# Graph attention on one core: three query tiles to a PSUM bank, and the heads going round the eight banks

**Trace summary.** How to read it: one execution, slowest core, us unless ns; L and a number is a source line. 1 busy time by engine, 2 the same in 40 slices (tenths; PEclk the granted TensorE clock), 3 DMA queues, 4 the chain that set the end, 5 groups by cost and what they waited for, 6 DMA issues and landing times.

```text
span 645.1 us, 21312 instructions
## 1 busy us (share of the span) xinstructions
PE 579.9 (90%) x9526; PEld 484.7 (75%) x9526; DVE 529.8 (82%) x682; ACT 486.3 (75%) x379; POOL 79.3 (12%) x159
## 2 busy tenths in 40 slices
PE   3899969797998998798999999899799889899997
PEld 2566549796998998798999999899698544444443
DVE  4779878999899899979979999989992579995321
ACT  2879999999999999689798999898500368886000
POOL 3533030000000000000003000000000355441000
PEclk9789989799898999899799999899999889999999
DMA  8977551011010030110111110100016000000212
GB/s 299 372 290 288 176 169 68 3 68 67 3 68 34 38 120 15 68 68 3 68 29 42 68 68 4 68 35 37 2 42 223 2 0 2 2 2 1 109 71 82
DMA packets 16383, 51.14 MB, mean 79 GB/s; under 512 B 5152, under 2 KB 5408, under 8 KB 13216
## 3 DMA queue, kind: packets, MB, share of 16 engines
q1 hardware_dynamic: 15904, 49.70, 20.5%
q10 hardware_dynamic: 384, 0.00, 0.0%
HBM read 45.36 MB, written 4.33 MB: 77 GB/s over the span
## 4 chain that ended last, share of the span: by engine, by line
PE 36%; ACT 27%; DVE 27%; issue 6%; DMA 2%; POOL 1%; DVEq 0%; ACTq 0%; POOLq 0%
ACT region L533 26%; PE bank L1100 10%; PE bank L1117 8%; DVE region L839 8%; PE bank L1013 7%; DVE region L831 5%; PE bank L1104 5%; DVE sums L848 3%; DVE vparts L977 2%; DVE region L945 1%; DVE lnst L947 1%; DVE region L957 1%; DMA s1row<-s_rows 1%; PE bank L1168 1%; PE bank L1035 1%
## 5 line engine op out<-in xcount | busy, mean ns | idle before, releaser
L1100 PE MATMUL bank<-vparts,region 128*128 128x132 f16 x4096 | 378.1, 224 | 36.4 <-DVE sums L848 24.8
L1100 PEld LDWEIGHTS bank<-vparts,region 128*128 128x128 fp8e4 x4096 | 372.6, 98 | 39.7 <-issue 39.6
L1104 PE MATMUL bank<-vparts,adjT 128*128 128x66 f16 x4096 | 377.4, 195 | 0.9 <-issue 0.9
L1104 PEld LDWEIGHTS bank<-vparts,adjT 128*128 128x128 fp8e4 x4096 | 369.6, 99 | 1.1 <-issue 1.1
L533 ACT ACTIVATE region<-s1row,sharps 128x2048 fp8e4<-128x2048 f32 x182 | 345.7, 1989 | 21.5 <-DMA s1row<-s_rows 13.6
L839 DVE TENSOR_TENSOR region<-region,adjT 128x2048 uint32<-128x2048 uint32 x64 | 146.4, 2287 | 5.4 <-ACT region L533 4.3
L831 DVE TENSOR_SCALAR region<-s1row,negs 128x2048 uint8<-128x2048 f32 x74 | 93.8, 1279 | 0.0
L848 DVE TENSOR_REDUCE sums<-bank 128x132 f32<-128x264 f32 x128 | 49.5, 423 | 28.2 <-PE bank L1104 28.2
L1117 PE MATMUL bank<-region,adjT 128*128 128x512 f16 x256 | 56.1, 379 | 0.0
L1117 PEld LDWEIGHTS bank<-region,adjT 128*128 128x128 fp8e4 x256 | 25.0, 98 | 30.2
L1168 PE MATMUL bank<-wout,region 128*128 128x512 f16 x192 | 46.4, 394 | 0.0
(11 more groups left out here) (139 smaller groups left out, 507.2 us busy)
## 6 DMA issues: line engine op xcount, KB each, us to landing
region<-in_adj SPq DMA_DIRECT2D x8, 2048.0 KB, 9.4
s1row<-s_rows SPq DMA_DIRECT2D x16, 1024.0 KB, 4.6
s1row<-in_x SPq DMA_DIRECT2D x4, 1024.0 KB, 7.8
region<-in_x SPq DMA_DIRECT2D x4, 1024.0 KB, 10.5
out_x<-s1row SPq DMA_DIRECT2D x16, 256.0 KB, 2.0
region<-in_L_gnn_W_seq SPq DMA_DIRECT2D x1, 1024.0 KB, 5.5
vparts<-in_L_gnn_W_out SPq DMA_DIRECT2D x1, 1024.0 KB, 11.4
vparts<-in_L_gnn_weight SPq DMA_DIRECT2D x1, 1024.0 KB, 5.0
```

Source lines behind the costliest of these rows:

```text
L1100: pe.matmul(bank[b][:, q * HC:(q + 1) * HC], masks[:, j % SLOTS, key, tile], vparts[:, j % 2, key, :], start=key == 0 and q == 0, stop=Fal ...
L1104: ins = pe.matmul(bank[b][:, q * HC + 2 * C:(q + 1) * HC], adjT8[:, key, tile], vparts[:, j % 2, key, 2 * C:HC], start=False, stop=key == ...
```

**Old kernel.**

| | us |
|---|---|
| median of 3 runs | 639.75 (637.56 to 646.25) |
| profiled execution, its own time | 646.92 |
| its span | 645.1 |
| PE busy | 579.9 (90%) |
| VectorE (DVE) busy | 529.8 (82%) |
| ScalarE (ACT) busy | 486.3 (75%) |
| L1100, first matmul of a pair, 4096 times: idle before it | 36.4 |

**Task.**

```python
h = jnp.maximum(_layernorm(x, axis=-1), 0.0)
x = x + _L0_gnn_ref(h, adj, L0_gnn_W_seq, L0_gnn_a1, L0_gnn_a2, L0_gnn_W_out, L0_gnn_b_out)
h = jnp.maximum(_layernorm(x, axis=-1), 0.0)
x = x + _L1_gnn_ref(h, adj, ...)              # quantised layer, not touched here

def _L0_gnn_ref(x, adj, W_seq, a1, a2, W_out, b_out):      # N = 2048, 512 features, H = 16 heads of 32
    seq = (x @ W_seq).reshape(N, H, DH)
    score1 = jnp.einsum('nhd,d->hn', seq, a1)
    score2 = jnp.einsum('nhd,d->hn', seq, a2)
    scores = score1[:, :, None] + score2[:, None, :]
    scores = jax.nn.leaky_relu(scores, negative_slope=ALPHA)     # ALPHA = 0.2
    scores = scores + (1.0 - adj)[None, :, :] * MASK_VAL         # MASK_VAL = -65500
    attn = jax.nn.softmax(scores, axis=-1)
    hidden = jnp.einsum('hij,jhd->ihd', attn, seq).reshape(N, D_IN)
    hidden = hidden @ W_out + b_out
    return jax.nn.elu(hidden)
```

**Patch.** A bank now holds three query tiles (the sixth bank of a head one), so a head takes six banks. Bank b of head h is bank (6 h + b) mod 8; since four heads make 24 banks, three rounds, TensorE's loop body of four heads is kept. The wait of TensorE for `evac_done` keeps its form, but the count starts at 8 with 6 to a head, so a bank waits for the evacuation eight banks earlier. An evacuation reduces three tiles at once, and VectorE makes three in group 2 and three in group 3: two ahead of the mask product and one behind it. The last head is combined in 9 and 7 tiles.

```diff
--- before.py
+++ after.py
@@ -62,8 +62,9 @@
     UG = NT // JG
     SLOTS = 2
     BODY = 4
-    NB = 8
-    QB = NT // NB
+    NB = 6
+    QB = 3
+    FIRST_HALF = 3 * QB
     HB = 8
     LB = 8
     NP = NT // 2
@@ -72,7 +73,7 @@
 
     ACT_FIRST = [2, 2, 2, 3]
     ACT_OF = [[3, 3, 3, 2], [3, 3, 3, 3]]
-    assert N % (4 * P) == 0 and NT == 16 and H % BODY == 0 and NT == NB * QB
+    assert N % (4 * P) == 0 and NT == 16 and H % BODY == 0 and NB * BODY % 8 == 0 and NB == -(-NT // QB)
 
     def act_share(h, g):
         return ACT_OF[h % 2][g] if h else ACT_FIRST[g]
@@ -190,6 +191,13 @@
 
 
         bank = [ctx.enter_context(nc.psum_tensor(f"bank{i}", [P, 512], F32)) for i in range(8)]
+
+        def acc_bank(h, b):
+            return bank[(NB * h + b) % 8]
+
+        def acc_tiles(b):
+            return range(QB * b, min(QB * (b + 1), NT))
+
         bank16 = [b[:].bitcast(F16).rearrange("p (t n) -> p t n", t=8) for b in bank]
 
 
@@ -795,7 +803,7 @@
             scale_factors()
 
 
-            dve.sem_inc(evac_done, NB)
+            dve.sem_inc(evac_done, 8)
 
             def wout_peak():
 
@@ -845,8 +853,9 @@
                     dve.wait_ge(bank_full, h * (NB - 1) + b + 1)
                 else:
                     dve.wait_ge(mask_free, (h + 1) * UG)
-                dve.tensor_reduce(sums[:, h % 2, QB * b:QB * (b + 1)].rearrange("p q a c -> p (q a) c"),
-                                  bank[b][:, 0:QB * HC].rearrange("p (k l c) -> p k c l", k=QB * 2, l=2),
+                tiles = acc_tiles(b)
+                dve.tensor_reduce(sums[:, h % 2, tiles.start:tiles.stop].rearrange("p q a c -> p (q a) c"),
+                                  acc_bank(h, b)[:, 0:len(tiles) * HC].rearrange("p (k l c) -> p k c l", k=len(tiles) * 2, l=2),
                                   AX_X, ALU.add).then_inc(evac_done, 1)
 
             combines = [0]
@@ -857,7 +866,7 @@
                 n = combines[0]
                 count = tiles.stop - tiles.start
                 part = sums[:, h % 2, tiles]
-                dve.wait_ge(evac_done, NB + h * NB + tiles.stop // QB)
+                dve.wait_ge(evac_done, 8 + h * NB + -(-tiles.stop // QB))
                 dve.tensor_tensor(part, part, uvals[:, tiles, h, :].unsqueeze(3).to_broadcast([P, count, 2, C]), ALU.mult
                                   ).then_inc(comb_mul, 1)
                 dve.wait_ge(comb_mul, n)
@@ -909,12 +918,11 @@
                         dve.wait_ge(adjT_lo, NP)
                         dve.wait_ge(adjT_hi, NP)
                     if h and g >= 2:
-                        for b in (4 * g - 8, 4 * g - 7):
+                        for b in (3 * g - 6, 3 * g - 5):
                             evacuate(h - 1, b)
                     adjacency(h, g)
                     if h and g >= 2:
-                        for b in (4 * g - 6, 4 * g - 5):
-                            evacuate(h - 1, b)
+                        evacuate(h - 1, 3 * g - 4)
                     if h and g == 0:
                         stage_values(h, slice(0, NT))
                 if h:
@@ -932,8 +940,8 @@
             for b in range(NB):
                 evacuate(H - 1, b)
                 if b == NB // 2 - 1:
-                    combine(H - 1, slice(0, NT // 2))
-            combine(H - 1, slice(NT // 2, NT))
+                    combine(H - 1, slice(0, FIRST_HALF))
+            combine(H - 1, slice(FIRST_HALF, NT))
 
 
             for t in range(C_STEPS):
@@ -1094,14 +1102,14 @@
                                 pe.wait_ge(evac_done, head * NB + (b + 1))
                             if g == 0 or b == 0:
                                 settled(pe)
-                            for q in range(QB):
-                                tile = slice((b * QB + q) * P, (b * QB + q + 1) * P)
+                            for q, t in enumerate(acc_tiles(b)):
+                                tile = slice(t * P, (t + 1) * P)
                                 for key in range(g * JG, (g + 1) * JG):
-                                    pe.matmul(bank[b][:, q * HC:(q + 1) * HC], masks[:, j % SLOTS, key, tile],
+                                    pe.matmul(acc_bank(j, b)[:, q * HC:(q + 1) * HC], masks[:, j % SLOTS, key, tile],
                                               vparts[:, j % 2, key, :], start=key == 0 and q == 0, stop=False,
                                               skip_group_check=True)
 
-                                    ins = pe.matmul(bank[b][:, q * HC + 2 * C:(q + 1) * HC], adjT8[:, key, tile],
+                                    ins = pe.matmul(acc_bank(j, b)[:, q * HC + 2 * C:(q + 1) * HC], adjT8[:, key, tile],
                                                     vparts[:, j % 2, key, 2 * C:HC], start=False, stop=key == NT - 1,
                                                     skip_group_check=True)
                             if g == UG - 1 and b < NB - 1:
```

**Effect.** Change in run time: -2.7%.

The changed kernel took 624.33 us (median of 4 runs, 623.67 to 625.69) beside 639.2 us for the kernel before; the ratio is 0.9728, 95% interval 0.9673 to 0.9782. Each ratio under the experiments is to the kernel before, timed again beside that run (median 641.2 us, and 638.88 us for the last two runs); two of its executions, 646.57 and 646.69 us, were in a slow state and are left out of the ratios.

What follows compares the result with a forecast made beforehand. VectorE was taken to bound the loop at about 23 us a head against TensorE's 22.5. From 639.75 us, up to 31 us of waits and lost clock came off and 8 us went back: 617 us, range 603 to 632.

Steps and rivals of the forecast that it cites:

- the step of the prediction on which the rest stands: Six banks on a ring of eight: a head's other banks need only the first four evacuations of the head before.
- Most of the 24.8 us of TensorE's waits for evacuations will go: Loop over the heads: TensorE waited 24.8 us in 15 places, up to 3.5 us at once; most should go.
- Half of the 13 us lost to the clock will go: Seven stretches with a stall, 100 to 425 us, lose about 13 us by lower granted clock; perhaps half goes.
- The sum: Most of 24.8 us plus perhaps half of 13 us, up to 31 us, off 639.75, with 8 us kept: 617 us.
- VectorE then bounds the loop and keeps 8 us: VectorE's own head takes about 23 us against TensorE's 22.5, keeping about 0.5 us a head, 8 us in all.
- VectorE's place in the order is what makes bank 6 late: Bank 6 waits for the seventh evacuation, behind two 2.2 us mask products and VectorE's own masks; TensorE wants it after 4.2 us.
- Six evacuations of three tiles equal eight of two: An evacuation keeps a fixed part, so six of 1.5 times the elements cost as much as eight before.
- The rival: Evacuations grow 1.5 with their elements, about 0.38 us more a head, stalls kept: 6 us lost, 646 us; slower given 0.05.

Runs made afterwards that it cites:

- the run without the ring: Changed kernel with bank b of a head always bank b, so banks 6 and 7 are unused in the loop: 634.28 us, ratio 0.9890 to the kernel before.
- the second trace of the kernel before: The kernel before, unchanged, profiled again because its first profiled execution (646.92 us) was slower than its median: 642.11 us.

**Why the prediction was right in direction and range, and its gain too large by half.**

The forecast was 617 us, a gain of 22.75 us on 639.75; the gain was 14.9 us (639.2 to 624.33).

**The main cause.** TensorE no longer has to find every bank of the last head evacuated when it comes round again. With three tiles to a bank but bank b always bank b, the kernel took 634.28 us; with the heads going round the eight banks it took 624.33 us. So 10 us of the gain belong to the two spare banks. That was the step of the prediction on which the rest stands: the first two banks of a head need no evacuation of the head before, and the last two are wanted a head later. In the trace of the changed kernel no head waits for an evacuation at its first two banks.

What this saves shows best at VectorE. TensorE's own waits for evacuations differ by 3.9 us only between the two (14.5 and 10.6), but VectorE's waits for TensorE to fill a bank by 9.7 (19.5 and 9.8), with the same work of VectorE in the loop (371.7 and 371.1 us), and the loops by 10.2 us. TensorE stands still about 3 us each time its loop of four heads turns, at heads 4, 8 and 12. Without the two spare banks VectorE waited for a bank behind each of these turns, 7.2 us in all. With them TensorE is so far ahead that the first bank of these heads had been full for 3.2, 2.6 and 0.9 us (by the ends of matmuls in the trace, which are modelled) when VectorE came for it, and VectorE waits for no bank until the last head is through. A stretch at half clock followed each of the three turns in the trace without the spare banks, and in the changed kernel's only the one at head 12; but there too VectorE did not wait.

The Trainium skill ("Perfetto Trace Analysis", section "Matmul Optimizations") says to use all eight PSUM banks. The kernel before did that too; the run without the ring used six in its loop and was not slower than it, at 634.28 us to 641.2 us. So here it was not the number of banks in use that paid, but how long before its reuse a bank is given back.

**The rest, 5 to 7 us,** stays when the ring is taken away (639 to 641 us before, 634.28 us without the ring). It belongs to three tiles to an evacuation and the new order among the masks, which were not tried apart. TensorE's waits for evacuations do not show it (15.4 and 14.5 us); its pauses without a releaser do, 5.5 us before and 1.1 us without the ring. From VectorE's side the two traces differ by 2.6 us less work in the loop (374.3 and 371.7) and 3.5 us less waiting for banks.

**"Most of the 24.8 us of TensorE's waits for evacuations will go": wrong.** Three of the 15 waits, 3.03, 2.95 and 3.46 us, stand at the first matmul of heads 4, 8 and 12, where TensorE's loop turns. The list of waits named the evacuation for them; the pause was the turn. With eight heads in the body of the changed kernel the pauses at heads 4 and 12 were gone, and in the changed kernel itself the three are still there, 2.95, 2.95 and 2.93 us. The Trainium skill ("Runtime: NRT & Kernel Launch", section "Instruction fetch mechanics") says that a taken branch out of the fetched instructions stalls until the target page is loaded; the 3 us at each turn agree with that, but no run here separates the fetch from the branch. Of the other 15.4 us 10.6 stayed, behind VectorE's start and behind the single jobs that it does between heads: after 3.8 us of work for the second layer, the fourth evacuation of head 13 came 1.65 us too late.

**"Half of the 13 us lost to the clock will go": not seen in the medians.** Between the second trace of the kernel before and that of the changed kernel the loss fell from 9.7 to 3.2 us. But the granted clock of the changed kernel's four runs was 0.967, 0.972, 0.977 and 0.988 at 625.69, 624.06, 623.67 and 624.60 us; the profiled one had the highest clock and not the lowest time. Over 13 runs of the kernel before the mean was 0.975, over these four 0.976. Where VectorE sets the pace, a slower TensorE uses up its lead first.

The sum also mixed two executions. Its 24.8 and 13 us were read from a profiled execution of 646.92 us and taken off a median of 639.75. Between that execution and the profiled one of the changed kernel (624.60 us) the gain was 22.3 us, close to the forecast, but by luck: about 12 us of it were lost clock and 5 us waits for evacuations, where the forecast had 6 and nearly 25.

**"VectorE then bounds the loop and keeps 8 us": the right limit, and the term that was too small.** In the changed kernel VectorE sets the pace, as said above. But it takes 24.1 us a head (337.6 us for 14 heads, from its first evacuation of one head to that of the next), 1.5 us more than TensorE's 22.6 and not 0.5. The prediction took 23 us from a single head of 22.89 us, the shortest of fifteen in that trace: heads without a single job take 22.8 and 24.0 us in turn, as VectorE makes one mask more in every second one, and single jobs of 2.3, 2.3 and 3.8 us come on top.

This limit stands only just above the next. With 31.5 us less of VectorE's work in the loop (one mask product of four left out) the kernel took 622.15 us, 2 us less by the medians and nothing by the ratios, and VectorE waited 33.4 us for banks: TensorE, with its turns and its half clock, is the limit then. Fewer turns of the loop alone gave nothing, 628.11 us. Both together made it 612.30 us. A sum that takes away the waits of one engine and adds a rest at the other can't see that; VectorE's work and its waits, 371.1 and 9.8 us, with some 8 us of short gaps, give the changed kernel's loop of 388.8 us.

**"VectorE's place in the order is what makes bank 6 late": in part.** The prediction had TensorE wait for bank 6, whose evacuation stands behind masks that VectorE makes for the next head. That bank had about half of the waits for evacuations of the kernel before (7.6 of 15.4 us in its second trace). With VectorE lighter by 32 us the kernel before took 630.77 us, 8 us less, and still had 11.7 us of these waits while VectorE itself waited 41.4 us for banks. So the old reuse stalls TensorE also with a VectorE that has time to spare; 6.2 of the 11.7 us are in head 1, where VectorE starts late. Of the gap between old and new layout 10 of 17 us (by the ratios, 1.6% of 2.7%) were left with it light.

**"Six evacuations of three tiles equal eight of two": right,** 2.6 us a head to 2.8. The rival, an evacuation that grows with its elements and 646 us, did not occur: one took 0.57 us for 0.42.

**What to carry to other kernels.**

Look at which bank a stage wants first and when its former content is read out: two banks more than a head needs let TensorE run ahead, so that its pauses no longer stop VectorE, and here that was worth 10 us of 640. Before a wait is booked as a gain, place each of its long entries in the program; entries that come at the turns of a loop will stay. Then ask which engine still waits for the other: pauses of the one that is ahead cost nothing, and taking them away gave nothing here. Where two engines are nearly level, relief of one is soon stopped by the other.

**What the runs showed of the hardware.**

At a turn of its loop TensorE stands still for 2.9 to 3.5 us with four heads in the body and for 4.7 us with eight, whatever the list of waits calls it.

In both traces of the kernel before TensorE stands still in group 1 of head 6 with nothing that it waits for, for 2.69 us. The first trace in short stretches around it (columns as above):

```profile
261.00:262.00 1.00, 1.00 (x27) 1.00 (x25) 0.93 (x3) 0.00 (x0) 0.00 (x0) 1.00 0.96 385
262.00:263.00 1.00, 0.44 (x10) 0.29 (x7) 1.00 (x2) 0.00 (x0) 0.00 (x0) 1.00 0.14 41
263.00:264.00 1.00, 0.00 (x0) 0.00 (x0) 0.96 (x2) 0.85 (x1) 0.00 (x0) 1.00 0.00 0
264.00:265.00 1.00, 0.00 (x0) 0.00 (x0) 1.00 (x1) 1.00 (x1) 0.00 (x0) 1.00 0.00 0
...
266.00:269.00 3.00, 3.00 (x39) 3.00 (x38) 2.93 (x5) 2.94 (x2) 0.00 (x0) 0.50 0.02 5
```

From 261 to 262 us the DMA engines are 96% busy with the row of the next head. The queue of instructions, which had brought a packet every 3 to 6 us or so over the 45 us before, brought none from 250 to 262 us and one between 262 and 263 us:

```profile
q8 instruction: 1, 0.02, 5.8%
```

TensorE starts again at 265.1 us, and from 265.7 us at half clock (1.2 GHz). That the row's load held up the fetch fits in time; it was not tried. The load began only at about 259.5 us, so it does not explain why the queue was still before that. But a gap of 13.6 us between two packets without a load at its end (449.0 to 462.6 us in this trace) brought a pause of 0.23 us only, and one of 15.0 us with a load at its end (145.2 to 160.2 us) a pause of 2.42 us. Half clock did not follow each pause: after the turns of the changed kernel, equal within 0.02 us, it came at 386 us and not at 196 and 293 us.
